# Attention to gate-up in a quantised Flamingo block: last attention pass reordered, first gate-up tile in two parts

**Profiler page.** How to read it: one execution, slowest core, us unless ns; L and a number is a source line. 1 busy time by engine, 2 the same in 40 slices (tenths; PEclk the granted TensorE clock), 3 DMA queues, 4 the chain that set the end, 5 groups by cost and what they waited for, 6 DMA issues and landing times.

```text
span 756.0 us, 13388 instructions
## 1 busy us (share of the span) xinstructions
PE 623.1 (82%) x4492; PEld 361.1 (48%) x4492; DVE 615.7 (81%) x1104; ACT 370.6 (49%) x483; POOL 327.6 (43%) x339
## 2 busy tenths in 40 slices
PE   2633487899898988755999999999999369999996
PEld 2532353464555455553555555555555135555553
DVE  1989896799999999877778887888785788888882
ACT  1645478999999998842132212221221124343331
POOL 7977503556565655623211111121110157777751
PEclk9655598999999999977999999999999769999999
DMA  6972811223232222371300000000000001111122
GB/s 238 378 308 79 297 40 26 76 60 87 59 87 59 87 66 69 101 242 41 107 1 0 0 0 0 0 0 0 1 29 1 0 0 57 57 57 55 58 70 70
DMA packets 36344, 55.99 MB, mean 74 GB/s; under 512 B 6368, under 2 KB 20704, under 8 KB 36304
## 3 DMA queue, kind: packets, MB, share of 16 engines
q1 hardware_dynamic: 31648, 37.19, 15.7%
q0 software_dynamic: 4656, 18.29, 6.7%
HBM read 30.94 MB, written 18.22 MB: 65 GB/s over the span
## 4 chain that ended last, share of the span: by engine, by line
PE 40%; DVE 30%; issue 12%; ACT 8%; POOL 4%; DMA 3%; SPq 1%; DVEq 1%; POOLq 0%; ACTq 0%
PE PS L1006 21%; PE PS L1065 9%; DVE H L1498 4%; DVE mixed L1472 2%; POOL H L563 2%; ACT H L1194 2%; DVE XG L1807 2%; DVE XG L1808 2%; PE PS L1052 1%; PE PS L816 1%; DVE w_gu L1421 1%; ACT PS L1321 1%; DVE H L1378 1%; SPq L439 1%; DVE H L1491 1%
## 5 line engine op out<-in xcount | busy, mean ns | idle before, releaser
L1006 PE MATMUL PS<-w_gu,mixed 128*128 128x464 f16 (+1 forms) x1152 | 229.9, 359 | 4.1 <-DVE mixed L1693 3.2
L1006 PEld LDWEIGHTS PS<-w_gu,mixed 128*128 128x128 f16 x1152 | 112.3, 98 | 113.6 <-issue 9.8
L1065 PE MATMUL PS<-w_down,qa_all 128*128 128x512 f16 (+1 forms) x352 | 105.7, 382 | 3.6 <-DVE mixed L1847 2.5
L588 POOL TENSOR_TENSOR H<-H 128x1024 f16<-128x1024 f32 x32 | 76.5, 2389 | 52.7 <-ACT H L1200 49.3
L638 POOL TENSOR_TENSOR qa_all<-qa_all,a_blk 128x512 f32<-128x512 f32 x16 | 16.9, 1058 | 159.7 <-DVE qa_all L1617 159.7
L1472 DVE TENSOR_REDUCE mixed<-PS 128x2 f32<-128x1024 f32 x64 | 77.9, 1217 | 9.6 <-PE PS L816 5.6
L1282 ACT ACTIVATE mixed<-PS,sc 128x464 f32<-128x464 f32 (+1 forms) x48 | 30.6, 637 | 94.3 <-PE PS L1006 94.3
L1194 ACT ACTIVATE H<-PS 128x1024 f32<-128x1024 f32 x64 | 65.7, 1027 | 11.2 <-PE PS L841 10.5
L1700 DVE SCALAR_TENSOR_TENSOR H<-PS,sc,mixed 128x464 f32 (+3 forms) x48 | 33.3, 694 | 43.3 <-ACT mixed L1282 43.3
L1200 ACT CAST H<-H 128x1024 f16<-128x1024 f32 x64 | 67.1, 1048 | 1.5
L860 PEld LDWEIGHTS PS<-mixed,H 128*128 128x128 f16 x1536 | 54.3, 99 | 28.1 <-issue 23.8
(11 more groups left out here) (205 smaller groups left out, 1182.1 us busy)
## 6 DMA issues: line engine op xcount, KB each, us to landing
H<-h_blk SPq DMA_DIRECT2D x192, 32.0 KB, 1.9
wt_scratch<-H SPq DMA_DIRECT2D x10, 512.0 KB, 9.0
H<-in_x SPq DMA_DIRECT2D x16, 256.0 KB, 6.1
qa_all<-in_ctx_in SPq DMA_DIRECT2D x16, 256.0 KB, 2.7
x_scratch<-H SPq DMA_DIRECT2D x16, 256.0 KB, 2.0
xt_scratch<-H SPq DMA_DIRECT2D x16, 256.0 KB, 2.8
xg<-x_scratch SPq DMA_DIRECT2D x16, 256.0 KB, 2.7
out_y<-xg SPq DMA_DIRECT2D x16, 256.0 KB, 2.0
```

The source lines that it names most:

```text
L588: nc.gpsimd.tensor_tensor(p_lo[slot], p32[half], p_hi[slot], ALU.subtract).then_inc(p_lower_ready[half], 1)
L1006: last = nc.tensor.matmul(PS[:, 2 * w + slot, 0:w_n], a[u][:, jt * P:(jt + 1) * P], b[:, cc:cc + w_n], start=(k == 0), stop=(k == 3 * NT - 1))
L1065: last = nc.tensor.matmul(PS[:, 6 + u, :], a[u][0:r, it * P:(it + 1) * P], b[0:r, it * N:(it + 1) * N], start=(it == 0 and k == 0), stop=( ...
```

**Starting point.**

| | us or share |
|---|---|
| median of three runs | 757.77 |
| the profiled execution, its own time | 757.94 |
| span of its profile | 756.0 |
| PE (TensorE) busy | 623.1 us, 82% |
| DVE (VectorE) busy | 615.7 us, 81% |
| ACT (ScalarE) busy | 370.6 us, 49% |
| POOL (GpSimd) busy | 327.6 us, 43% |
| gate-up products, L1006 | 1152 in the page's group, 359 ns mean |
| ScalarE's copy of the upper probabilities (3, half 0) ends | 318.37 |
| first rounding step of tile 0 on VectorE starts | 340.83 |
| first gate-up product starts | 349.89 |
| transposes of tile 1 between its neighbour's chunks | 361.44 |

**Computes.**

```python
def _quant_act(x2d, reorder_index, select_num):      # select_num = 128
    g = jnp.maximum(jnp.max(jnp.abs(x2d)) / (448.0 * 6.0), 1e-08)   # one maximum over all tokens
    xr = (x2d / g)[:, reorder_index]
    n = xr.shape[1] - select_num
    normal = _fp8_block_qdq(xr[:, :n])
    outl = xr[:, n:]
    q1 = _fp8_block_qdq(outl)
    q2 = _fp8_block_qdq(outl - q1)
    return jnp.concatenate([normal, q1, q2], axis=1), g

# attention, for 32 batches of (64 channels, 512 positions)
q = Wq @ LN(x) + bq ; k = Wk @ ctx + bk ; v = Wv @ ctx + bv
o = gamma * (v @ softmax(q.T @ k, axis=-1).T) + ctx
x = x + tanh(g_xattn) * o

# feed-forward on 2048 tokens, 512 -> 1376 -> 512
A, g = _quant_act(LN(x), ri_in, 128)
h = silu(A @ Wg.T * g) * (A @ Wu.T * g)
Am, gm = _quant_act(h, ri_mid, 128)
x = x + tanh(g_ffn) * (Am @ Wd.T * gm)
```

**Change tried.** In the last attention pass, GpSimd issues the first four gathers after its lower half of the last probabilities instead of before it. VectorE aggregates 13 tiles' statistics in step 2 of that pass instead of 15 after it, copies x1 tiles 4 and 5 ahead of the lower half in step 3, and does the residual and the statistics of tile 14 after the pass's last lower half. ScalarE computes the round constant of gate-up tile 0 between the copies of the last x1 tiles. Gate-up tile 0 is quantised, transposed and split in two parts, three normal blocks and the outlier block; the products of chunks 0 and 1 over the first three blocks come ahead of the rest, with the outlier block transposed between them. The pairs of semaphores of three maxima become one pair (not shown; the counts waited for are 1, 2 and 3).

```diff
--- before
+++ after
@@ -615,7 +615,7 @@
                     i1, u1, a1 = later(ii, n // 2, 1)
                     if n % 2 == 1 and a1 <= ahead:
                         residual_base(i1, u1)
-                    if ahead == 0 and n == 2:
+                    if ahead == 0 and n == 3:
                         gather_group(0)
 
             split_max(0, 0)
...
@@ -666,7 +666,13 @@
 
 
             pool.wait_ge(x_gathered[0], NT * 16)
-            times_scale(0, 0)
+            n = NB - SELECT // BLK
+            pool.wait_ge(round_steps, 2)
+            nc.gpsimd.tensor_tensor(blk(qa[0][:, 0:N - SELECT]), blk(qa[0][:, 0:N - SELECT]), bc(a_blk[:, 0:n], n),
+                                    ALU.mult).then_inc(first_rescaled, 1)
+            pool.wait_ge(a_rounded[0], 1)
+            nc.gpsimd.tensor_tensor(blk(qa[0][:, N - SELECT:N]), blk(qa[0][:, N - SELECT:N]), bc(a_blk[:, n:NB], NB - n),
+                                    ALU.mult).then_inc(a_rescaled[0], 1)
             add_outliers(0, 0)
             pool.wait_ge(x_gathered[1], NT * 16)
             copy_out(1, 0)
...
@@ -992,21 +998,22 @@
                     last = nc.tensor.transpose(PS[:, 6 + u, jt * P:(jt + 1) * P], qa[0][:, jt * P:(jt + 1) * P], ident[:, :])
                 last.then_inc(a_transposed[u], 1)
 
-            def gate_up(ii, u, c):
+            def gate_up(ii, u, c, jts=range(NT)):
                 n = 3 * u + c
                 slot = n % 2
                 since(pe, silu_done[slot], ii * 3 + n // 2)
                 since(pe, h_ready[slot], ii * 3 + n // 2)
                 w_n = CHUNK[c]
                 for w in range(2):
-                    k = 0
-                    for jt in range(NT):
+                    k = 3 * jts[0]
+                    for jt in jts:
                         for a, b in ((at_hi, w_hi), (at_hi, w_lo), (at_lo, w_hi)):
                             cc = jt * GU + w * HID + CSTART[c]
                             last = nc.tensor.matmul(PS[:, 2 * w + slot, 0:w_n], a[u][:, jt * P:(jt + 1) * P],
                                                     b[:, cc:cc + w_n], start=(k == 0), stop=(k == 3 * NT - 1))
                             k += 1
-                last.then_inc(gate_up_done[slot], 1)
+                if jts[-1] == NT - 1:
+                    last.then_inc(gate_up_done[slot], 1)
 
             def gate_up_pass(ii, ahead):
                 for u in range(2):
...
@@ -1016,20 +1023,30 @@
                         gathered_back(i2, u2)
                     since(pe, a_upper[u], ii + 1)
                     since(pe, a_lower_ready[u], ii + 1)
-                    gate_up(ii, u, 0)
-                    gate_up(ii, u, 1)
+                    rest = range(NT - 1, NT) if isinstance(ii, int) and ii == 0 and u == 0 else range(NT)
+                    gate_up(ii, u, 0, rest)
+                    gate_up(ii, u, 1, rest)
                     if a1 <= ahead:
                         a_transpose(i1, u1)
                     gate_up(ii, u, 2)
 
             gathered_back(0, 0)
-            pe.wait_ge(a_max_rows, 1)
-            nc.tensor.transpose(A_TOPS, sc[:, 25:26].broadcast_to([P, P]), ident[:, :]).then_inc(a_max_all, 1)
+            pe.wait_ge(max_rows, 2)
+            nc.tensor.transpose(A_TOPS, sc[:, 25:26].broadcast_to([P, P]), ident[:, :]).then_inc(max_all, 1)
             gathered_back(0, 1)
             for t in range(E + 4, TILES):
                 x1_transpose(t)
             pe.wait_ge(x1_staged[1], E)
-            a_transpose(0, 0)
+            pe.wait_ge(first_rescaled, 1)
+            for jt in range(NT - 1):
+                last = nc.tensor.transpose(PS[:, 6, jt * P:(jt + 1) * P], qa[0][:, jt * P:(jt + 1) * P], ident[:, :])
+            last.then_inc(first_transposed, 1)
+            pe.wait_ge(first_upper, 1)
+            pe.wait_ge(first_lower, 1)
+            gate_up(0, 0, 0, range(0, NT - 1))
+            pe.wait_ge(a_quantised[0], 1)
+            nc.tensor.transpose(PS[:, 6, N - P:N], qa[0][:, N - P:N], ident[:, :]).then_inc(a_transposed[0], 1)
+            gate_up(0, 0, 1, range(0, NT - 1))
             passes_ahead(pe, gate_up_pass)
...
@@ -1266,8 +1283,6 @@
             normalise_back(0, 0)
             x1_out(E + 4)
             normalise_back(0, 1)
-            for t in range(E + 5, TILES):
-                x1_out(t)
 
             def a_hi(ii, u):
                 since(act, a_transposed[u], ii + 1)
...
@@ -1304,9 +1319,15 @@
                         a_hi(i1, u1)
                     silu(ii, 3 * u + 2)
 
+            x1_out(E + 5)
             act.wait_ge(a_scale_ready, 1)
             a_constant(0, 0)
-            a_hi(0, 0)
+            x1_out(E + 6)
+            x1_out(E + 7)
+            act.wait_ge(first_transposed, 1)
+            nc.scalar.copy(at_hi[0][:, 0:N - P], PS[:, 6, 0:N - P]).then_inc(first_upper, 1)
+            act.wait_ge(a_transposed[0], 1)
+            nc.scalar.copy(at_hi[0][:, N - P:N], PS[:, 6, N - P:N]).then_inc(a_upper[0], 1)
             a_constant(0, 1)
             passes_ahead(act, gate_up_pass)
...
@@ -1518,14 +1539,19 @@
                         since(dve, x1_ready[u_s], i_s + 1)
                     if more2:
                         row_max(i2b, n2, 0)
+                    if ahead == 0 and n == 2:
+                        aggregate(0, TILES - 3)
+                    if ahead == 0 and n == 3:
+                        x1_out(4)
+                        x1_out(5)
                     if not (first and n == 0):
                         p_lower(*((ii, n - 1) if n else (ii - 1, 3)), 1)
                     if not (first and n < 2):
                         batch_out(m2b, nm2)
                     if stats_now:
                         stats_x1(i_s, u_s)
-                    if ahead == 0:
-                        for t in ((0,), (1,), (2, 3), (4, 5))[n]:
+                    if ahead == 0 and n < 3:
+                        for t in ((0,), (1,), (2, 3))[n]:
                             x1_out(t)
                     if more2:
                         row_max(i2b, n2, 1)
...
@@ -1536,11 +1562,8 @@
                             extremes(ii * 2 - 2 + u)
                         if a1 <= ahead:
                             v_lower(i1, u1)
-                        if not (first and u == 0):
+                        if not (first and u == 0) and not (ahead == 0 and n == 3):
                             residual(ip, up)
-                    if ahead == 0 and n == 3:
-                        since(dve, x1_ready[0], PAIRS)
-                        stats_x1(PAIRS - 1, 0)
 
             CHAIN1 = 5
...
@@ -1583,14 +1606,15 @@
             passes_ahead(dve, attention_pass)
             p_lower(PAIRS - 1, 3, 1)
             batch_out(PAIRS - 1, 2)
+            residual(PAIRS - 1, 0)
+            dve.wait_ge(x1_ready[0], PAIRS)
+            stats_x1(PAIRS - 1, 0)
             batch_out(PAIRS - 1, 3)
             extremes(TILES - 2)
-            aggregate(0, TILES - 1)
             residual(PAIRS - 1, 1)
-            for u in range(2):
-                dve.wait_ge(x1_ready[u], PAIRS)
+            dve.wait_ge(x1_ready[1], PAIRS)
             wv.step(stats_x1(PAIRS - 1, 1))
-            wv.step(aggregate(TILES - 1, TILES))
+            wv.step(aggregate(TILES - 3, TILES))
             variances()
             wv.step(extremes(TILES - 1))
             layernorm_scales(2)
...
@@ -1683,8 +1707,11 @@
                 ch.step(stt(A, m, ROUND_FP8_LEAST, t, ALU.add, ALU.add))
                 ch.step(stt(A, m, ROUND_FP8_LEAST, A, ALU.add, ALU.subtract, reverse1=True))
                 left_over(t[:, N - SELECT:N], A[:, N - SELECT:N], t, a_rounded[u], ii + 1)
-                for _ in second_quantisation(ch, a_blk[:, u * NB + NB - OB_N:(u + 1) * NB], t, a_outliers[u]):
-                    pass
+                for i, _ in enumerate(second_quantisation(ch, a_blk[:, u * NB + NB - OB_N:(u + 1) * NB], t, a_outliers[u])):
+                    if isinstance(ii, int) and ii == 0 and u == 0 and i == 5:
+                        dve.wait_ge(first_upper, 1)
+                        tt(at_lo[0][:, 0:N - P], PS[:, 6, 0:N - P], at_hi[0][:, 0:N - P],
+                           ALU.subtract).then_inc(first_lower, 1)
                 ch.close()
 
             def a_lower(ii, u):
...
@@ -1756,7 +1783,8 @@
             scale_x(0, 0, tops_00)
             round_x(0, 0)
             scale_x(0, 1)
-            a_lower(0, 0)
+            dve.wait_ge(a_upper[0], 1)
+            tt(at_lo[0][:, N - P:N], PS[:, 6, N - P:N], at_hi[0][:, N - P:N], ALU.subtract).then_inc(a_lower_ready[0], 1)
 
             for i in range(4):
                 dve.wait_ge(x1t_stored[i], TILES // 4 * 16)
...
```

More of the change, by code:

```diff
@@ L254, in flamingo_block @@
         dve_steps = sem("dve_steps")
-        w_max_rows = sem("w_max_rows")
-        w_max_all = sem("w_max_all")
+        max_rows = sem("max_rows")
+        max_all = sem("max_all")
         w_power = sem("w_power")
@@ L307, in flamingo_block @@
         x1t_stored = [sem(f"x1t_stored{i}") for i in range(4)]
```

(28 more changed lines are left out.)

**Outcome.** New time over old: 0.991, so faster.

The changed kernel takes 751.61 us (median of 8 runs, 748.85 to 755.53) against 759.29 us for the kernel before (8 runs beside it, 755.96 to 762.66): ratio 0.991, interval 0.9886 to 0.9933, so 5.1 to 8.7 us less. The forecast was 750.0 us in a range of 745.5 to 755.0.

The account below looks back on a forecast made before the run. No engine is full from 316 to 350 us: a chain of short steps bounds, then TensorE's gate-up products. First product 9.3 us sooner less 1.4 given back makes 7.9 us; likeliest 750.0 us, range 745.5 to 755.0.

Parts of the forecast that it names:

- The layernorm 3.7 us sooner: Last attention pass: gathers behind GpSimd's last lower half end the last product about 3.9 us sooner; with fewer aggregations, 3.7 us.
- No wait for the moved gathers: Start of gate-up tile 0's quantisation: the sum held no cost for gathers landing after the layernorm is ready.
- worst case: Strongest way to a slower kernel: late gathers (3 us), low clock (5 us), VectorE and GpSimd dragging; 760 us, slower 0.04.
- The round constant 1.2 us sooner: Quantisation of tile 0: ScalarE's round constant started behind three copies though its input was there, then waited for one; 1.2 us.
- 4.4 us from three blocks sent ahead: Gate-up tile 0: from start of rounding to first product 4.7 us instead of 9.1, so 4.4 us less.
- Given back 1.4 us: Gate-up start: outlier transpose between chunks (0.25 us), tile 2's transposes (0.44), tile 1's late quantisation (some 0.7); 1.4 us.
- The same cost of the low clock: First gate-up products: 12 of 48 at the low clock took 4.1 us, the other 36 took 6.95; same cost expected again.

**Why the prediction was right, and where its terms missed.**

The forecast was 750.0 us (745.5 to 755.0); the kernel took 751.61 us, ratio 0.991 with an interval of 0.9886 to 0.9933. The main cause is waiting taken out of a chain in which no engine is full. Counted from a common mark in the last attention pass, ahead of everything that was moved, the first gate-up product comes 9.48 us sooner, and the first product of the next tile, from where TensorE is kept busy, 7.81 us sooner. Both halves of the change have a share. With the reordering alone (tile 0 of gate-up in one part as before) the ratio was 0.9953 and the next tile's first product came 3.72 us sooner. With the two parts alone (gathers, VectorE's order and the round constant as before) the ratio was 0.9977 and that product came 3.84 us sooner. Only 2.74 us of the 3.84 arose behind the start of the rounding, where the two parts act.

- **The layernorm 3.7 us sooner, because GpSimd's gathers leave the last probabilities alone.** Right in its mechanism, a little small: the last step of the layernorm's scales came 4.26 us sooner. GpSimd's last lower half started 2.47 us sooner. TensorE's two sets of 24 small products, which took 1.48 and 1.47 us after 2.49 us of idling, took 0.90 us each after 0.76 us of idling. The last product ended 4.01 us sooner. VectorE did not take it up at once: it had tile 14's residual and statistics in front of it and started 0.73 us after the product's end instead of 0.04 us. The 15 aggregations that had left the path more than paid for that. With the gathers alone put back ahead of the lower half, the layernorm's last step came 3.91 us later and the ratio was 0.9958. So the place of four DMA issues on GpSimd is the larger of the two pieces of the reordering that were undone by themselves.
- **A contention that the sum left out, and that cost nothing.** Before, GpSimd's lower half (2.13 us from 320.97) ran over the start of VectorE's (321.87), which took 2.33 us; after, the two hardly overlap and VectorE's takes 1.26 us. In the kernel with the two parts alone the overlap is there and so are the 2.33 us. The Trainium skill, GPSIMD Engine Reference, section 8 (Key points), says that GpSimd shares its SBUF interfaces with VectorE, with contention for VectorE instructions with two SBUF inputs. By that rule, the trace agrees: both lower halves are a subtraction of two operands in SBUF, and VectorE's ends 1.1 us behind GpSimd's. TensorE did not wait for it: VectorE's half was ready at 324.20, and the products that read it started at 325.38, behind TensorE's own transposes. The row of VectorE's half before:

```profile
321.87 2.33 DVE L1498 TENSOR_TENSOR H<-H 128x1024 f16<-128x1024 f32 x1
```

- **No wait for the moved gathers.** This step failed, at a small price. The forecast kept late gathers for its worst case, with 3 us, and put nothing for them into its sum. They are late: the last of the four is issued at 330.60 in the trace after, and TensorE can transpose the tokens at 334.63, when the layernorm's scales are almost ready. The block maxima of tile 0 start 1.40 us behind the last layernorm step instead of 0.99, so 0.41 us is lost; with the reordering alone it was 1.06 us, and with the gathers put back nothing. The Trainium skill, DMA: Bandwidth & Descriptors, section Anatomy of one DMA, puts the fixed cost of a DMA issued by GpSimd at about 2.0 us, beside the time for its bytes. Here the gather landed 4.03 us behind its issue, with other transfers under way (DMA share 1.02 from 328 to 336 us), and for this gather the measurement decides.
- **The round constant 1.2 us sooner.** Right: it starts 0.09 us behind its input instead of 1.39 us. Layernorm, gather and constant together start the rounding 5.13 us sooner; 4.9 were forecast. The constant's new place was not undone by itself in any run.
- **4.4 us from three blocks sent ahead.** Right: 4.71 us from the rounding to the first product instead of 9.06, and 4.72 us in the kernel with the two parts alone.
- **Given back 1.4 us.** Measured 1.67 (9.48 less 7.81). TensorE waited 0.95 us for tile 1's quantisation where 0.7 was forecast; that quantisation must wait for tile 0's late outlier transpose. The transposes of tile 2 took the 0.44 us forecast and the outlier transpose 0.11 instead of 0.25. Another 0.41 us, which the forecast did not have, lies right ahead of tile 1's first product, and the first 48 products won some 0.3 us back.
- **The same cost of the low clock.** Right on the mean, but the term is not as steady as forecast. The kernel before needed 11.55 us for its first 48 products against 9.56 us for 48 at the full clock, 2.0 us extra; the one with the reordering alone needed 12.32 us. The first 18 products took 5.22, 5.40, 5.57 and 6.55 us in the four kernels that split the tile, against about 3.6 us at the full clock.

The sum of these terms was 7.9 us, and the traces give 7.81. That the two meet so closely is in part luck: the layernorm gave 0.56 us more than forecast, against 0.41 us lost to the gather and 0.27 us more given back, and one trace of each kernel is not good to 0.1 us (1.10 us arose without a cause in the kernel's text in the trace of the two parts alone). The median came out 1.6 us above the forecast. The forecast started from 757.77 us, the median of three runs of the kernel before; its eight runs beside the changed kernel had 759.29 us, so the two medians differ by 7.68 us. The run times scatter by several us whatever the change: the same mark stands between 307.89 and 314.28 us in six traces of kernels that do the same up to it. The rest, from tile 1's first product to the end, was 389.3 to 390.4 us in all six. The ratio's interval of 5.1 to 8.7 us holds the 7.8 us.

What stays open is the worth of VectorE's new order by itself. With it undone, the rounding started 1.17 us later in the trace and the first gate-up product 0.82 us later, but the ratio was 0.992 (0.9888 to 0.9951), not to be told from that of the whole change.

**What to carry to other kernels.**

In a chain of short steps, look for an engine that does something nobody waits for just ahead of something everybody waits for: four DMA issues of some 1.25 us each on GpSimd held up the last attention product. Split the first tile of a pipeline by what can be known early; here three of the four blocks went ahead, the first product came 4.35 us sooner behind the start of the rounding, and TensorE had 36 products to do without the fourth. Before moving a DMA later, compare its landing (4.0 us behind its issue here) with the time at which its first reader could start: this one came 0.41 us too late. When a change is worth 1% and the stages ahead of it scatter by several us, count both traces from the last event that the change cannot have moved.

**What the runs showed of the hardware.**

- Operations on two SBUF operands on GpSimd and VectorE slow each other in these traces, and the one that starts second is the longer one. Before, GpSimd's addition at L606 took 2.24 us when VectorE's lower half had started 0.11 us ahead of it (310.88 and 310.99). After, with the aggregations in between, the addition starts first and takes 1.27 us, and VectorE's lower half takes 1.57 instead of 1.23 us. Before and after:

```profile
310.88 1.23 DVE L1498 TENSOR_TENSOR H<-H 128x1024 f16<-128x1024 f32 x1
...
310.99 2.24 POOL L606 TENSOR_TENSOR H<-H 128x512 f32<-128x512 f32 x1 [1.82 <-DVE H L1491]
```

```profile
316.09 0.97 DVE L1452 BATCH_NORM_AGGREGATE ln<-H 128x2 f32<-128x6 f32 x13
...
316.20 1.27 POOL L606 TENSOR_TENSOR H<-H 128x512 f32<-128x512 f32 x1 [1.82 <-DVE H L1512]
...
316.98 1.57 DVE L1519 TENSOR_TENSOR H<-H 128x1024 f16<-128x1024 f32 x1
```

- The moment at which the granted clock falls behind an idle time differs from run to run. After the same 2.49 us of idling, the first 24 small products took 1.48 us in the kernel before and 0.90 us in the one with the two parts alone, where the clock fell about 0.8 us later and the next 24 took 1.53 us. With the gathers put back TensorE idled 3.79 us, and the two sets took 1.43 and 1.52 us. In the three kernels in which it idled 0.76, 0.75 and 1.17 us ahead of its last small products the clock stayed at 2.4 GHz and a set took 0.90 us. So both sets stayed quick only in the three traces with the short idle time. The clock (the columns are told below) in the kernel before, in the one with the two parts alone, and in the changed kernel:

```profile
324.00:326.00 2.00, 2.00 (x28) 1.94 (x26) 0.71 (x3) 0.38 (x1) 0.06 (x1) 0.50 0.32 96
```

```profile
327.00:329.00 2.00, 2.00 (x27) 1.76 (x24) 0.67 (x3) 0.56 (x1) 0.64 (x1) 0.50 0.25 77
```

```profile
323.00:329.00 6.00, 4.61 (x90) 3.95 (x87) 5.14 (x12) 5.94 (x9) 4.83 (x3) 1.00 0.63 182
```

- Behind the long chain of the quantisation the first gate-up products run at the lower clock in every trace. The granted clock of the changed kernel, from the view by stretches (columns: stretch, its length, busy time of PE, PEld, DVE, ACT and POOL with their instructions, then PEclk, the DMA share and GB/s):

```profile
336.00:344.00 8.00, 4.12 (x24) 3.88 (x23) 6.33 (x18) 3.69 (x7) 1.76 (x3) 0.71 1.02 368
344.00:348.00 4.00, 2.75 (x9) 1.00 (x8) 3.36 (x10) 0.48 (x1) 1.31 (x3) 0.50 0.05 14
348.00:352.00 4.00, 4.00 (x21) 2.00 (x20) 1.89 (x5) 0.89 (x2) 0.09 (x1) 0.90 0.00 0
352.00:356.00 4.00, 4.00 (x24) 2.27 (x23) 3.59 (x9) 1.02 (x2) 1.06 (x1) 1.00 0.00 0
```

From 344 to 348 us the clock is at its lower level, 1.2 GHz, and from 352 us at 2.4 GHz. The first gate-up products paid for this in all six traces, though they started between 340.06 and 349.89 us.
